# Router, expert loads and the start of the feed-forward in one program part

## What was changed

`route_phase` is taken out. Its work stands in functions that `route_parts` returns and that `ffn_phase` calls at the head of each engine's stream, so that no meeting of the engines lies between router and feed-forward. The first expert's W1 and W2 are loaded on the SyncE queue, the second's on ScalarE's queue. The biases of all 8 experts are loaded ahead, and the two that are needed are picked by products with columns of zeros and a one (`pick_col`). GpSimd weights W2 instead of VectorE. Groups 0 and 1 are turned and copied before the first product by W1. The psum tile `psR` stays allocated and serves as one of the two `psY` tiles. Lines that are the same in the old and the new router are left out below.

```diff
-def route_phase(nc, d, s):
...
+def route_parts(nc, d, s, sb, sem, psH, psY):
...
+    pick_col, pick_w, b2_weights = sb("pick_col", [E, 2]), sb("pick_w", [E, 2]), sb("b2_weights", [E, P])
...
+    b1_all, b2_all = sb("b1_all", [E, FF]), sb("b2_all", [E, CH])
...
+    def load_expert(eng, k):
+        eng.wait_ge(chosen_made, 1)
+        at = bass.ds(eng.value_load(chosen[0:1, k:k + 1], min_val=0, max_val=E - 1), 1)
+        eng.dma_start(s["w1"][:, k * FF:(k + 1) * FF], d["W1e"][at].rearrange("o c f -> (o c) f")).then_inc(w1_loaded[k], 16)
+        eng.dma_start(w2_raw[:, half_of(k), :], d["W2e"][at].rearrange("o (c p) d -> p (o c) d", p=P)).then_inc(w2_loaded[k], 16)
+    def sync(sp):
+        sp.dma_start(wr[:], d["Wr"]).then_inc(loaded, 16)
+        sp.dma_start(br[:], d["br"].rearrange("(o e) -> o e", o=1)).then_inc(loaded, 16)
+        for k in range(len(CHUNKS)):
+            load_x2(sp, d, s, 0, k)
+        sp.dma_start(b1_all[:], d["b1e"]).then_inc(biases_loaded, 16)
+        sp.dma_start(b2_all[:], d["b2e"]).then_inc(biases_loaded, 16)
+        for k in ("gamma", "beta"):
+            sp.dma_start(s[k][:], d[k].rearrange("(o c) -> o c", o=1).broadcast_to([P, CH])).then_inc(affine_loaded, 16)
+        load_expert(sp, 0)
+    def scalar(act):
+        act.wait_ge(max_made, 1)
+        nc.scalar.activation(vec[:, 0], psH[0:1, 1, 0:E], ACT.Exp, bias=scal[:, 0:1], accum_out=scal[:, 1:2]).then_inc(own_a, 1)
+        act.wait_ge(probs_ready, 1)
+        nc.scalar.activation(vec[:, 3], vec[:, 2], ACT.Exp, bias=scal[:, 3:4], accum_out=scal[:, 4:5]).then_inc(own_a, 1)
+        load_expert(act, 1)
+        act.wait_ge(gap_made, 1)
...
+    def gpsimd(pool):
...
+        pool.wait_ge(w_col_made, 1)
+        for k in range(2):
+            pool.wait_ge(w2_loaded[k], 16)
+            nc.gpsimd.tensor_scalar(s["w2"][:, half_of(k), :].rearrange("p f c -> p (f c)"),
+                                    w2_raw[:, half_of(k), :].rearrange("p f c -> p (f c)"),
+                                    w_col[:, k:k + 1], None, ALU.mult).then_inc(w2_made, 1)
+        pool.wait_ge(affine_loaded, 2 * 16)
+        pool.wait_ge(b2_made, 1)
+    def tensor_first(pe):
...
+        pe.wait_ge(picks_made, 1)
+        for k in range(2):
+            ins = nc.tensor.matmul(psY[1][0:E, k:k + 1], pick[:, k, :], ones[0:1, 0:1], start=True, stop=True)
+        ins.then_inc(picks_turned, 1)
+    def tensor_late(pe):
+        pe.wait_ge(picks_kept, 1)
+        pe.wait_ge(biases_loaded, 2 * 16)
+        for f in range(NCHUNK):
+            k, c = divmod(f, FF // P)
+            ins = nc.tensor.matmul(psH[:, 3, f:f + 1], b1_all[:, c * P:c * P + P], pick_col[:, k:k + 1], start=True, stop=True)
+        ins.then_inc(b1_summed, 1)
+        pe.wait_ge(weights_made, 1)
+        nc.tensor.matmul(psH[:, 2, 0:2], s["ones"][0:1, :], w_pair[:], start=True, stop=True).then_inc(weights_spread, 1)
+        pe.wait_ge(b2_weighted, 1)
+        nc.tensor.matmul(psY[0][:, 0:CH], b2_weights[:], b2_all[:], start=True, stop=True).then_inc(b2_summed, 1)
+    def vector_first(dve, norm_first):
...
+        v.tensor_copy(chosen[:], chosen_f[:]).then_inc(chosen_made, 1)
+        dve.wait_ge(chosen_made, 1)
+        v.sem_inc(picks_made, 1)
...
+        v.tensor_tensor(scal[:, 5:6], val[:, 1:2], val[:, 0:1], ALU.subtract).then_inc(gap_made, 1)
+        norm_first()
+        dve.wait_ge(picks_turned, 1)
+        v.tensor_copy(pick_col[:], psY[1][0:E, 0:2]).then_inc(picks_kept, 1)
+        dve.wait_ge(own_a, 3)
+        L(v.tensor_scalar(scal[:, 9:10], scal[:, 6:7], 1.0, None, ALU.add))
+        L(v.reciprocal(w_pair[:, 0:1], scal[:, 9:10]))
+        v.tensor_tensor(w_pair[:, 1:2], scal[:, 6:7], w_pair[:, 0:1], ALU.mult).then_inc(weights_made, 1)
+    def split_weights(dve, k):
+        v = nc.vector
+        cols = slice(k * FF, (k + 1) * FF)
+        dve.wait_ge(w1_loaded[k], 16)
+        v.tensor_copy(s["w1_high"][:, cols], s["w1"][:, cols]).then_inc(w1_made, 1)
+        dve.wait_ge(w1_made, 2 * k + 1)
+        v.tensor_tensor(s["w1_low"][:, cols], s["w1"][:, cols], s["w1_high"][:, cols].bitcast(F32), ALU.subtract).then_inc(w1_made, 1)
+    def vector_biases(dve):
+        v = nc.vector
+        dve.wait_ge(weights_spread, 1)
+        v.tensor_copy(w_col[:], psH[:, 2, 0:2]).then_inc(w_col_made, 1)
+        dve.wait_ge(picks_kept, 1)
+        dve.wait_ge(w_col_made, 1)
+        v.tensor_tensor(pick_w[:], pick_col[:], w_col[0:E, :], ALU.mult).then_inc(w_col_made, 1)
+        dve.wait_ge(w_col_made, 2)
+        v.tensor_scalar(b2_weights[:], s["ones"][0:E, :], pick_w[:, 0:1], pick_w[:, 1:2], ALU.mult, ALU.add).then_inc(b2_weighted, 1)
+        dve.wait_ge(b1_summed, 1)
+        v.tensor_copy(s["b1"][:], psH[:, 3, 0:NCHUNK]).then_inc(b1_made, 1)
+    def vector_last(dve):
+        dve.wait_ge(b2_summed, 1)
+        nc.vector.tensor_copy(s["b2"][:], psY[0][:, 0:CH]).then_inc(b2_made, 1)
...
         stats, work, coef = sb("stats_d", [P, TPB, 6]), sb("work_d", [P, 6, TPB]), sb("coef_d", [P, 2, 2, TPB])
         psT = ctx.enter_context(nc.psum_tensor("psT_d", [P, 2, 512], F32))
         psH = ctx.enter_context(nc.psum_tensor("psH_d", [P, NCHUNK, 512], F32))
-        psY = ctx.enter_context(nc.psum_tensor("psY_d", [P, 2, 512], F32))
+        psY = [ctx.enter_context(nc.psum_tensor("psY_d", [P, 512], F32)), s["psR"]]
+        route = route_parts(nc, d, s, sb, sem, psH, psY)
         loaded, stored = s["x2_loaded"], [sem(f"stored_out_{i}") for i in range(len(CHUNKS))]
         normed = s["normed_d"]
         turned, copied, raised, gelued, lowered = (sem(f"{k}_d") for k in ("turned", "copied", "raised", "gelued", "lowered"))
...
                         sp.dma_start(d["out"][bass.ds(BLOCK_A * n + HALF_A * h, HALF_A), P:N, :].rearrange("a b c -> b a c"),
                                      o_buf[64 * h:64 * h + 64, lo:hi, :]).then_inc(stored[k], 16)
+            route["sync"](sp)
             for S in range(LAST_D + 1):
                 if S + NG < SLOTS_D and S % 2 == 1:
                     sp.wait_ge(normed, S + 1)
...
                 need(act, raised, NCHUNK * (G - 1))
                 nc.scalar.copy(xT_high[:, G % 2, :], psT[:, G % 2, :]).then_inc(copied, 1)
+            route["scalar"](act)
             copy_turned(0)
+            copy_turned(1)
+            act.wait_ge(route["b1_made"], 1)
             for S in range(LAST_D + 1):
                 if S < SLOTS_D:
                     for f in range(NCHUNK):
...
                         if f == 0:
                             need(act, lowered, S - 1)
                         nc.scalar.activation(hT[:, S % 2, f, :], psH[:, f, :], ACT.Gelu, bias=s["b1"][:, f:f + 1]).then_inc(gelued, 1)
-                if S + 1 < SLOTS_D:
+                if 1 <= S < SLOTS_D - 1:
                     copy_turned(S + 1)
                 for G in SCALED_IN.get(S, []):
                     chain_done(act, G)
...
                 need(pe, v_made, G - 1)
                 for i in range(4):
                     for f in range(NCHUNK):
-                        ins = nc.tensor.matmul(psY[:, G % 2, i * CH:i * CH + CH], hT[:, G % 2, f, i * P:i * P + P],
+                        ins = nc.tensor.matmul(psY[G % 2][:, i * CH:i * CH + CH], hT[:, G % 2, f, i * P:i * P + P],
                                                s["w2"][:, f, :], start=(f == 0), stop=(f == NCHUNK - 1))
                 ins.then_inc(lowered, 1)
+            route["tensor_first"](pe)
             turn(0)
+            turn(1)
+            route["tensor_late"](pe)
             for G in range(SLOTS_D):
                 pe.wait_ge(copied, G + 1)
                 pe.wait_ge(split, G + 1)
                 for f in range(NCHUNK):
+                    if G == 0:
+                        pe.wait_ge(route["w1_made"], 2 + 2 * (f * P // FF))
                     need(pe, gelued, NCHUNK * (G - 1) + f + 1)
                     high, low = (s[w][:, f * P:f * P + P] for w in ("w1_high", "w1_low"))
                     nc.tensor.matmul(psH[:, f, :], high, xT_high[:, G % 2, :], start=True, stop=False)
                     nc.tensor.matmul(psH[:, f, :], high, xT_low[:, G % 2, :], start=False, stop=False)
                     nc.tensor.matmul(psH[:, f, :], low, xT_high[:, G % 2, :], start=False, stop=True).then_inc(raised, 1)
-                if G + 1 < SLOTS_D:
+                if 1 <= G < SLOTS_D - 1:
                     turn(G + 1)
+                if G == 1:
+                    pe.wait_ge(route["w2_made"], 2)
+                    pe.wait_ge(route["b2_made"], 1)
                 if G > 0:
                     lower(G - 1)
             lower(SLOTS_D - 1)
...
                 nc.gpsimd.tensor_tensor(x2b[:, par, 4 * g:4 * g + 4, :], x2[:, 4 * g:4 * g + 4, :], spread(s["beta"][:]),
                                         ALU.add).then_inc(x2b_made, 1)
+            route["gpsimd"](pool)
             add_rows(0)
             for S in range(LAST_D + 1):
                 for G in SCALED_IN.get(S - 1, []):
...
```

(150 more changed lines are left out.)

## The computation

```python
x = x + conv_ref(ln_c(x), l_pair, protein_pair, inter_pair, ...)
t = x.reshape(1, 192 * 192, 128)
t = t + ffn_ref(ln_t(t), Wr, br, W1, b1, W2, b2, gamma, beta)

def ffn_ref(x, ...):
    logits = mean(x, axis=1) @ Wr + br                     # one row of 8
    w = softmax(logits)
    w = softmax(w * where(w * N > capacity, capacity / (w * N), 1.0))
    top_w, top_i = top_k(w, 2)                             # the same for all tokens
    top_w = softmax(top_w)
    h = gelu(xf @ W1[e] + b1[e])                           # 128 -> 256, for each chosen expert
    y = h @ W2[e] + b2[e]                                  # 256 -> 128
    out = sum over e of top_w[e] * y[e]
    return layer_norm(out + x) * gamma + beta
```

## Baseline

| | us |
|---|---|
| median of 3 runs | 1477.86 (1474.34 to 1480.62) |
| profiled execution | 1476.01 |
| its span | 1474.3 |
| TensorE busy | 1361.6 (92%) |
| VectorE busy | 1225.5 (83%) |
| GpSimd busy | 1007.1 (68%) |
| ScalarE busy | 983.9 (67%) |

### One profiled run, no edit

How to read it: one execution, slowest core, us unless ns; L and a number is a source line. 1 busy time by engine, 2 the same in 40 slices (tenths; PEclk the granted TensorE clock), 3 DMA queues, 4 the chain that set the end, 5 groups by cost and what they waited for, 6 DMA issues and landing times. The chain is left out here.

```text
span 1474.3 us, 32179 instructions
## 1 busy us (share of the span) xinstructions
PE 1361.6 (92%) x9869; PEld 1134.6 (77%) x9869; DVE 1225.5 (83%) x4155; ACT 983.9 (67%) x2293; POOL 1007.1 (68%) x1555
## 2 busy tenths in 40 slices
PE   5999999999999986899789999499999999999993
PEld 2877778877778865788666666389999999999983
DVE  6998999998999863677699999567888888888996
ACT  3888888888888864344367777246677676776763
POOL 3999999999999984445378888324555555555663
PEclk9999999999999998999999999799999999999997
DMA  9999999999999978989689996211222322232222
GB/s 212 209 261 247 261 237 256 244 258 254 255 244 249 244 191 258 282 273 289 181 254 299 297 299 198 104 30 44 86 72 72 87 72 87 72 85 74 73 57 72
DMA packets 358375, 270.63 MB, mean 184 GB/s; under 512 B 60710, under 2 KB 333054, under 8 KB 358206
## 3 DMA queue, kind: packets, MB, share of 16 engines
q1 hardware_dynamic: 356924, 268.16, 69.4%
q10 hardware_dynamic: 1010, 0.20, 0.1%
q0 software_dynamic: 272, 0.21, 0.1%
HBM read 174.16 MB, written 94.37 MB: 182 GB/s over the span
## 5 line engine op out<-in xcount | busy, mean ns | idle before, releaser
L1467 ACT ACTIVATE hT<-psH_d,b 128x512 f32<-128x512 f32 x288 | 198.0, 688 | 162.6 <-PE psH_d L1502 162.4
L1489 PE MATMUL psY_d<-w,hT 128*128 128x128 f32 x2304 | 268.9, 275 | 0.0
L1489 PEld LDWEIGHTS psY_d<-w,hT 128*128 128x128 f32 x2304 | 263.0, 192 | 0.1
L642 PE MATMUL psZ_a<-w_all,xT_a 128*128 128x128 f32 x1728 | 232.0, 278 | 4.9 <-DVE low_pp L717 4.9
L642 PE MATMUL psZ_a<-w_all,xT_block 128*128 128x384 f32 x576 | 214.6, 496 | 8.4 <-DVE low_ab L711 5.5
L642 PEld LDWEIGHTS psZ_a<-w_all,xT_a 128*128 128x128 f32 x1728 | 211.9, 193 | 7.5 <-issue 5.1
L566 ACT ACTIVATE sig_a<-psZ_a 128x256 f32<-128x256 f32 (+1 forms) x360 | 153.4, 426 | 88.1 <-PE psZ_a L642 51.2
L578 POOL TENSOR_SCALAR shared<-shared,coefs_early 128x128 f32<-128x128 f32 x468 | 203.2, 449 | 0.0
L629 PE MATMUL psT_a<-ident,shared 128*128 128x128 f32 x1152 | 187.0, 275 | 3.4 <-issue 2.0
L629 PEld LDWEIGHTS psT_a<-ident,shared 128*128 128x128 f32 x1152 | 142.1, 142 | 54.3 <-issue 27.7
L1526 POOL TENSOR_TENSOR u_d<-u_d,gamma 128x512 f32<-128x512 f32 x72 | 96.0, 1333 | 124.9 <-ACT u_d L1453 109.6
(11 more groups left out here) (218 smaller groups left out, 2940.7 us busy)
## 6 DMA issues: line engine op xcount, KB each, us to landing
shared<-in_x_dram SPq DMA_DIRECT2D x48, 512.0 KB, 5.7
scratch_xT<-xT_block SPq DMA_DIRECT2D x36, 512.0 KB, 5.3
shared<-scratch_xT SPq DMA_DIRECT2D x36, 512.0 KB, 5.0
scratch_x<-x_c SPq DMA_DIRECT2D x36, 512.0 KB, 4.2
shared<-scratch_x SPq DMA_DIRECT2D x36, 512.0 KB, 3.6
shared<-in_x_dram SPq DMA_DIRECT2D x48, 256.0 KB, 5.2
shared<-L_conv_protein_pair_dram SPq DMA_DIRECT2D x24, 512.0 KB, 7.6
shared<-in_L_conv_l_pair_dram SPq DMA_DIRECT2D x24, 512.0 KB, 8.9
```

What stands on the lines that cost most here:

```text
L642: ins = nc.tensor.matmul(out, turned_x(G, i, t0, size)[:, j * P:j * P + P], rhs[i], start=True, stop=True)
L1467: nc.scalar.activation(hT[:, S % 2, f, :], psH[:, f, :], ACT.Gelu, bias=s["b1"][:, f:f + 1]).then_inc(gelued, 1)
L1489: ins = nc.tensor.matmul(psY[:, G % 2, i * CH:i * CH + CH], hT[:, G % 2, f, i * P:i * P + P], s["w2"][:, f, :], start=(f == 0), stop=(f == ...
```

## Measured

New time over old: 0.9952, so close to no change.

| | before | after |
|---|---|---|
| median of 5 runs, us | 1477.86 (1474.34 to 1480.62) | 1470.46 (1468.26 to 1472.23) |
| profiled execution, us | 1476.01 | 1468.26 |
| its span, us | 1474.3 | 1466.4 |
| TensorE busy | 1361.6 (92%) | 1363.1 (93%) |
| VectorE busy | 1225.5 (83%) | 1228.7 (84%) |

The ratio is 0.9952, with a 95% interval of 0.9933 to 0.9971: the kernel is 7.4 us or 0.5% faster by the medians. TensorE does the same work and a little more; what became shorter is the time around it.

The account below looks back on a forecast made before the run. The prediction took TensorE to bound the feed-forward from the first W2 product to nearly its end. Savings of 4.9 us at the start and 2.0 between groups, about 7 us, gave 1471.0 us, range 1466.5 to 1475.5.

Parts of the forecast that it names:

- let the saved time pass to the end: Feed-forward from the first W2 product: TensorE busy 136.33 of 140 us, so time saved earlier moves the end nearly as much.
- the feared loss of pace from the joined program: Later feed-forward: TensorE loses 2.5% in 460 us, 11.5 us against 7 saved, about 1482 us; slower by over 0.5%: 0.07.
- a chain of small operations: Before W1's split on VectorE: pick columns, spread weights and b1 set the first W1 product at 947.2 us, about 4.9 earlier.
- the forecast 7.96: Start of the feed-forward: first W1 product estimated at 947.2 us, with the choice of the experts staying at 939.24 us.
- on an idle TensorE: During the router's weight loads: two groups are turned while TensorE is idle; no cost was given for it.
- let the chain end with the split of W1 on VectorE: Router's end: pick columns, spread weights and b1 stand ahead of W1's split on VectorE; first W1 product at 947.2 us.
- Forecast 2.0 us: Between groups 0 and 1: group 1, already turned, follows directly, saving about 2 us between 957.40 and 959.41 us.
- the sum of 6.9 us: Up to the first W2 product, expected at about 955.9 us: 4.9 + 2.0, given as about 7 us or 0.47%.
- the forecast 1471.0 us: Whole kernel: predicted time, range 1466.5 to 1475.5 us; chance of faster by over 0.5% 0.42, within 0.5% 0.51.
- was to stay where it is: Ahead of the feed-forward: everything up to the choice of the experts, at 939.24 us, stays unchanged.
- their start side by side: Expert loads after the choice: the second's starts beside the first's, so both W1 are there at about 944 us.

## Afterwards

### Why the prediction was right

**The main cause.** Turning, copying and splitting the first two groups of the feed-forward needs nothing from the router, and it no longer stands between the router's end and the first products. From the choice of the experts to the first product by W2 the kernel took 23.44 us before and 16.72 us after, 6.72 us less, and the rest of the program took the same time (511.6 and 511.5 us). The 6.72 us fall into three parts, the first two of which, 4.89 us, are this cause.

- 2.60 us at the first product by W1. With both groups turned only after the router's work, and everything else of the change kept, that product came 11.04 us after the choice instead of 8.44. In these 2.60 us are 1.08 us for which TensorE waited for b2's copy and the weighting of W2, as it did before at the meeting of the engines; in the changed kernel both are needed only for the first product by W2.
- 2.29 us between the first W1 and the first W2 product (10.57 us before, 8.28 after). Before, TensorE had a 2.2 us stretch without products by W1 between groups 0 and 1, in which group 1 was turned, copied and split. This part comes from having group 1 ready before group 0's products, and not from the router's waits: with both groups turned only after the router's work the stretch stayed away as well (7.43 us, or an estimated 8.4 us with as many products at TensorE's low clock as in the changed kernel). With only group 0 turned ahead, a stretch of 2.54 us came back, but the first W1 product came 0.98 us earlier, so that the net worth of turning group 1 ahead was 0.96 us in the profile of that run, and about 1.8 us at like clock.
- 1.83 us from the shorter end of the router itself: 12.87 us before and 11.04 us with the changed router but no work turned ahead. The last bias load, for which VectorE waited 3.55 us, is gone from the path, GpSimd weights W2, and the engines don't meet. These three were not separated.

**What the second queue did.** Nothing at the start that counts. With the second expert's loads put back on the first's queue the first W1 product came 8.45 us after the choice, against 8.44; the first W2 product came 0.44 us later, of which two more products at TensorE's low clock make 0.4 us. The Trainium skill says in "DMA: Bandwidth & Descriptors", section "Issuing engines are not separate DMA queues", that issuing from several engines saves only the time of issuing. The runs agree: the second W1 was issued 1.64 us behind the first, and 5 us ahead of its use. In the old router, where the last of eight loads was waited for, two queues alone let the product behind that wait start 2.55 us earlier, but saved only 1.51 us at the first W1 product: four issues on ScalarE delayed its last exponential to 3.07 us after the choice (1.08 before), and VectorE waited 2.27 us for it. The kernel time fell by 2.2 us, which its interval doesn't separate from none.

**TensorE bounds the rest.** The prediction let the saved time pass to the end, as TensorE was busy 136.33 of 140 us late in the feed-forward. That held: after the change it was 136.36 of 140 us, and the feared loss of pace from the joined program did not come. From 10.27 us to 470.8 us behind the first W2 product, the groups of the two kernels start within 0.1 us of each other.

**The start.** The prediction put the first W1 product 4.9 us earlier, bound by a chain of small operations and not by the loads. The mechanism held: no operation of the chain waited for a load. The size was a little off: 4.43 us instead of 4.9, or 8.44 us after the choice instead of the forecast 7.96. One term was put at nothing: the two groups were to be turned on an idle TensorE. That is so for group 0, but with group 0 alone turned ahead the bias products start 3.46 us after the choice and with both 4.43 us, and the first W1 product 7.46 and 8.44 us: the turning of group 1 costs 0.98 us there. Without it the product would have come 0.5 us before the forecast, so the rest of the chain was put too long by about as much. The forecast also let the chain end with the split of W1 on VectorE; it ended with TensorE's product with b2, 0.12 us behind that split. The chain included 1.86 us of bias products on TensorE, 0.56 us for the routing weights, a wait of 0.90 us for the weights of b2, and 0.79 us for the product with b2.

**Between the groups.** Forecast 2.0 us, measured 2.29 us. The start fell 0.5 us short and this 0.3 us over, so that the sum of 6.9 us met 6.72 us in the traces. That the time met the forecast 1471.0 us to 0.5 us (medians 1477.86 and 1470.46 us; ratio 0.9952, interval 0.9933 to 0.9971) is in part luck, as the interval alone spans gains of 4.3 to 9.9 us, and the choice of the experts, which was to stay where it is, stood at 939.24 us before and anywhere from 938.18 to 944.75 us in the four profiles with the changed router. The loads were told in the prediction as if their start side by side were part of the gain; the run with one queue showed that this step was not needed.

### What to carry to other kernels

Between two parts of a program, look for work of the second part that needs nothing from the end of the first, and give it to engines that wait there; here it counted in full, because the second part is bound by TensorE almost from its start to its end. Before small loads are spread over queues, ask whether anything waits for them: here a second queue was worth 0.01 us at the first product once the biases were off the path. A load issued on a computing engine delays the operations behind it on that engine, so give its consumer something to do in the meantime. Work put ahead isn't free either, if the same engine then has a chain to run: the turning of group 1 cost 0.98 us at the start and paid 1.94 us back, by the profiles with and without it, while that of group 0 was free, because TensorE stood idle then anyway.

### What the runs showed of the hardware that was not expected

TensorE's clock rose from the lower (1.2 GHz) to the higher level (2.4 GHz) at very different places of the same work. Counted from the first product by W1, full pace came after about 4.8 us in the changed kernel, 5.8 us with the loads on one queue (the same instructions on TensorE), and 3.3 us and 3.0 us with one group or none turned ahead. TensorE had been at work, with gaps, since 940.53 us in the changed kernel, and ran at the low level until 951.4 us. At 0.43 us for a product at the low and 0.23 us at the high level, this moved the first W2 product by up to 1.4 us (13 against 6 products), as much as some parts of the change. A single profile doesn't measure a step of half a microsecond beyond such a place.

The last 48 products into `psR`, ahead of the router, took 1.49 us in the profile before and 2.74 us in the profile after, behind the same 4.00 us of idle time and with the same code. The rows of the profiles before and after:

```profile
931.72 1.49 PE L1096 MATMUL psR<-x_c,coefs_c 128*1 128x128 f32 x48 [4.00 <-DVE coef L1136]
```

```profile
929.43 2.74 PE L1096 MATMUL psR<-x_c,coefs_c 128*1 128x128 f32 x48 [4.00 <-DVE coef L1136]
```

The granted clock had fallen in the second case (0.50 over 929 to 938 us, against 0.92 before). The other four profiles have 2.74 us too, that of the old router with two queues among them, so it isn't the change that does it. Moreover, the router's first operation on VectorE stood anywhere from 932.5 to 939.1 us in the six profiles, though the parts ahead of it hold the same instructions. What moves it stays open; it is why the measures here start at the choice of the experts.

The clock also falls near the end. Up to 470.8 us behind the first product by W2, the groups of all six profiles start within 0.1 us of each other. Then, in the profile of the kernel before, the granted clock is 0.75 from 1433.4 to 1440.1 us, with TensorE busy 6.59 of 6.70 us, and in the same stretch of the changed kernel it is 0.75 as well. With the two queues alone, and with both groups turned after the router's work, it is 1.00, and the last groups start 1.6 us earlier. So a profile's span, too, carries 1.6 us that no change made. TensorE was busy 13.7 to 13.8 of the 15.7 us before that place in all six, at full clock; what decides stays open.
